# Embedding tower on one core: ids spread by matmuls, hot tables regrouped, grams and layer 1 in alternating eighths

## The chip, the cores and the metric

The kernel runs on 1 core of one Trainium2 chip. The metric is the device time of one execution in microseconds (us); lower is better.

## What is computed

512 samples, each with 26 ids and a dense vector of 128. Every id picks a row of 128 floats from its own table; the 27 vectors of a sample (dense first) are multiplied pairwise, and the 351 products go with the dense vector (twice) into three layers.

```python
e = jnp.stack([tbl_0[ids[:, 0]], ..., tbl_25[ids[:, 25]]], axis=1)      # (512, 26, 128)
combined = jnp.concatenate([dense[:, None, :], e], axis=1)              # (512, 27, 128)
interactions = jnp.einsum('bfd,bgd->bfg', combined, combined)
flat = interactions[:, iu, ju]                                          # upper triangle, 351
h = jnp.concatenate([dense, flat, dense], axis=1)                       # (512, 607)
h = jnp.maximum(h @ W_top1 + b_top1, 0.0)                               # 512
h = jnp.maximum(h @ W_top2 + b_top2, 0.0)                               # 256
y = h @ W_top3                                                          # 1
```

The tables have 1000 rows (12 of them), 1250, 12500 or 125000 rows. All data is fp32.

## The kernel before

The batch is cut into 4 tiles of 128 samples. The aim of the first part is an array `xT` with the embedding dimension on the partitions and, for each sample, its 27 vectors side by side. It is filled in two ways.

*Cold tables.* GpSimd issues one indirect DMA for each table and tile (L315), 62 in all: 17 for each of tiles 0 and 1, 14 for each of tiles 2 and 3. TensorE transposes them in groups of up to four (`features`, L441 to L449, stages F), through the two PSUM banks `pA`, and ScalarE or VectorE copies them on (L209).

*Hot tables.* The 12 tables of 1000 rows are looked up by matmul. They go in six pairs ("duos"); the first nine tables serve all four tiles, the last three only tiles 2 and 3. A pair takes 8 steps (stages H, 48 in all). In one step VectorE compares the ids, which lie on every partition in `idb`, with a row number (`one_hot`, L380 to L387), which gives a matrix of zeros and ones; TensorE multiplies 128 rows of each table by it (L435), once with the rounded upper part of the table (`tab_hi`, made by ScalarE, L332) and once with the rest (`tab_lo`, made by VectorE, L377): 4 matmuls in a step, of 512 columns where all tiles are served and 256 where two are. One-hots are made three steps ahead, in a ring of four. The pairs use three PSUM areas of two banks each in turn (`pGG`, `pZZ`, `pHH`), and are copied to `xT` after their eighth step (`evacuate_hot`, L192 to L203). The ids reach `idb` by broadcast DMAs of 512, 384 or 256 KB (`load_ids`, L266), in SyncE's queue between the table transfers; the first of them is ahead of the first table piece.

*Then, for each tile:* G, the grams (L467): for each sample a matmul of its 27 vectors with themselves, 32 columns of the array wide, 4 samples side by side, in two halves of 64 matmuls, which the profile shows as 128 passes each; P, the products transposed (L479); Z, transposed again onto the partitions (L492); 1, layer 1 (L507), 16 matmuls of 128 by 128, shown as 32 passes; 2, layer 2 (L518), 16 passes; 3, layer 3 (L527). PSUM: grams and layer 1 share the two halves of `pGG`, Z, layer 2 and layer 3 share `pZZ`, F and P share `pA`. Every stage is followed by a copy or relu on ScalarE (first half) and VectorE (second half).

The order of the work is written out by hand: `BEHIND_STEP` says which stage follows a hot step, and `PLAN` lists all that comes from step 40 on (L77 to L81). Every engine walks through the same list in order, and does its own part of each stage. TensorE starts with 14 matmuls of the identity (28 passes, L532) as a warm-up.

```python
PLAIN = 40
PLAN = ("H40 H41 H42 H43 F2:1 G0:0 G1:0 H44 H45 P:0 F3:1 H46 Z:0 H47 F4:1 1:0 G0:1 2:0 G1:1 3:0 "
        "F0:2 P:1 F1:2 Z:1 F2:2 1:1 F3:2 G0:2 2:1 G1:2 3:1 F0:3 P:2 F1:3 Z:2 F2:3 1:2 F3:3 "
        "G0:3 2:2 G1:3 3:2 P:3 Z:3 1:3 2:3 3:3")
```

Of the kernel before, what the change touches and what calls it, by code (L numbers as in the profile page):

```python
# [5 lines left out]
B, D, NS = 512, 128, 26  # L6
# [10 lines left out]
HOT = tuple((f, 0) for f in (3, 5, 6, 10, 11, 12, 13, 16, 20)) + tuple((f, 2) for f in (21, 22, 25))  # L17
# [12 lines left out]
class Duo:  # L30


    def __init__(self, k):
        pair = HOT[2 * k:2 * k + 2][::-1]
        self.tables = tuple(f for f, _ in pair)
        self.first = tuple(first for _, first in pair)
        self.slot = NF - 2 - 2 * k
        self.col0 = tuple(P * first for first in self.first)
        self.width = tuple(B - c for c in self.col0)
        self.at = (0, self.width[0])  # L40
        self.cols = sum(self.width)
        self.copies = 1 if self.first[0] == self.first[1] else 2
        self.needed = min(self.first)
# [27 lines left out]
TAB_RING, PART_RING, OH_RING = 5, 3, 4  # L71
# [18 lines left out]
def schedule():  # L90
    for q in range(PLAIN):
# [20 lines left out]
A_USES = uses(lambda what, n, v: [(n, v % 2)] if what == "F" else [(0, v % 2), (1, (v + 1) % 2)] if what == "P" else [])  # L112
G_USES = uses(lambda what, n, v: [(n, n)] if what == "G" else [(0, 0), (1, 1)] if what == "1" else [])
# [15 lines left out]
def build(nc, ids_p, hot_ids, hot_tab, tables, dense_t, W1p, W1d, W2p, small, out):  # L129
# [3 lines left out]
    with ExitStack() as ctx:  # L133
# [13 lines left out]
        idb = sb("idb", [P, ID0[ND]], i32)  # L147
# [25 lines left out]
        pHot = [pGG, pZZ, pHH]  # L173
        pY = pZ[0][0:1, P:2 * P]
# [3 lines left out]
        s_idb = [sem(f"s_idb{k}") for k in range(ND)]  # L178
# [6 lines left out]
        g_full, g_free = [sem("g_full0"), sem("g_full1")], [sem("g_free0"), sem("g_free1")]  # L185
        s_first = sem("s_first")
# [5 lines left out]
        def evacuate_hot(eng, copy, k, which):  # L192
            d = DUOS[k]
            eng.wait_ge(s_step, HC * (k + 1))
            if d.copies == 1:
                t0 = d.first[0]
                copy(xs[:, t0:, :, d.slot:d.slot + 2],
                     pHot[k % 3][:, :].rearrange("p (f t c) -> p t c f", f=2, t=NT)[:, t0:, :, :]).then_inc(s_hot[k], 1)
            else:
                t0 = d.first[which]  # L200
                copy(xs[:, t0:, :, d.slot + which],  # L201
                     pHot[k % 3][:, which * 512 + d.col0[which]:(which + 1) * 512].rearrange("p (t c) -> p t c", c=P)
                     ).then_inc(s_hot[k], 1)  # L203
# [61 lines left out]
        def _(sp):  # L265
            def load_ids(k):  # L266
                sp.dma_start(idb[:, ID0[k]:ID0[k + 1]],
                             hot_ids[0, ID0[k]:ID0[k + 1]].partition_broadcast(P)).then_inc(s_idb[k], 16)
# [332 lines left out]
```

## Time and profile before

| | |
|---|---|
| timed runs, median (lowest to highest of 3) | 117.72 us (117.66 to 119.01) |
| profiled execution: its time | 118.04 us |
| profiled execution: its span | 116.2 us |
| busy: TensorE matmul, weight load | 99.9 us (86%), 84.6 us (73%) |
| busy: VectorE, ScalarE, GpSimd | 59.4 us (51%), 40.3 us (35%), 63.4 us (55%) |
| DMA | 16.02 MB, mean 138 GB/s; near 390 GB/s from 8 to 20 us |
| mean granted TensorE clock | 0.984 of full speed |
| costliest TensorE groups, busy | L435 in three areas, some 67 us; L507 15.2; L467 13.8; L448 10.0; L518 8.2 |

Times are microseconds from the span's start. PE is TensorE, PEld its weight loads, DVE VectorE, ACT ScalarE, POOL GpSimd, SP SyncE. Matmuls are pipelined and their ends are modelled: durations overlap, so the distance between two starts is what one costs. What stands in brackets behind a row is how long the engine was idle before it and what ended that; "issue" is a wait for nothing that the profile shows.

### The profile page before, as it was taken

To read this page: it belongs to the slowest core of one execution; us is meant where nothing else is said; L and a number is where in the kernel's file an instruction comes from. 1 tells how busy PE (TensorE), PEld (TensorE's weight loads), DVE (VectorE), ACT (ScalarE), POOL (GpSimd) and SP (SyncE) were. 2 spreads that over 40 slices of the span, in tenths; PEclk is the share of its full clock that TensorE was granted. 3 is DMA by queue.
4 is the path that set the end of the run, shared out by engine and by line. 5 is a ranking of instruction groups with operands and counts; after the bars stand their busy time and mean duration, and the time that the engine had idled before them with its cause. 6 is when DMAs were issued, how large, how long until landed. Compare 5 with 4: busy or idle time off the path is not lost.

```text
span 116.2 us, 3559 instructions
## 1 busy us (share of the span) xinstructions
PE 99.9 (86%) x1558; PEld 84.6 (73%) x1558; DVE 59.4 (51%) x107; ACT 40.3 (35%) x75; POOL 63.4 (55%) x69
## 2 busy tenths in 40 slices
PE   4957999999999969988898999579888898885992
PEld 4945778878888758767778889358787587863980
DVE  0019999999999499999233221223201332033020
ACT  5025357624830677820105313043211532123210
POOL 2777877777777777777777777777700000000000
PEclk9997699999999999999999999999999999999999
DMA  2999999999999952221512122112110000000000
GB/s 73 190 384 391 391 391 344 269 365 266 241 345 380 383 192 58 61 51 45 138 49 73 45 51 66 52 45 73 48 28 0 6 6 0 6 0 6 0 0 1
DMA packets 6049, 16.02 MB, mean 138 GB/s; under 512 B 1745, under 2 KB 2001, under 8 KB 5938
## 3 DMA queue, kind: packets, MB, share of 16 engines
q1 hardware_dynamic: 4050, 11.73, 31.1%
q0 software_dynamic: 1984, 4.07, 12.2%
q8 instruction: 12, 0.20, 0.7%
q14 instruction: 3, 0.02, 0.1%
HBM read 15.52 MB, written 0.00 MB: 134 GB/s over the span
## 4 chain that ended last, share of the span: by engine, by line
PE 70%; DVE 13%; issue 6%; DMA 5%; ACT 3%; SPq 1%; DVEq 0%
PE pGG L507 13%; PE pGG L435 13%; PE pGG L467 12%; PE pHH L435 8%; DVE onehot L386 8%; PE pZZ L518 7%; PE pZZ L435 6%; PE pA L448 5%; DMA tab<-in_hot_tab 5%; DVE tab_lo L377 3%; PE pA L479 2%; PE pZZ L492 2%; PE pZZ L527 2%; ACT xT L209 1%; DVE xT L201 1%
## 5 line engine op out<-in xcount | busy, mean ns | idle before, releaser
L315 POOL DMA_INDIRECT rows<-in_tbl,idx x62 | 62.6, 1009 | 20.0 <-issue 18.6
L386 DVE TENSOR_SCALAR onehot<-idb,row_of 128x1024 fp32r<-128x1024 int32 (+2 forms) x48 | 31.6, 710 | 0.0
L332 ACT CAST tab_hi<-tab 128x1024 fp32r<-128x1024 f32 (+2 forms) x14 | 13.0, 933 | 19.5 <-DMA tab<-in_hot_tab 18.3
L377 DVE TENSOR_TENSOR tab_lo<-tab,tab_hi 128x1024 fp32r<-128x1024 f32 (+2 forms) x14 | 14.9, 1066 | 9.0 <-ACT tab_hi L332 9.0
L467 PE MATMUL pGG<-xT 128*32 128x28 f32 x1024 | 13.8, 196 | 3.6 <-issue 1.3
L435 PE MATMUL pGG<-onehot,tab_hi 128*128 128x512 f32 x32 | 13.9, 435 | 3.0 <-DVE onehot L386 3.0
L467 PEld LDWEIGHTS pGG<-xT 128*32 128x32 f32 x1024 | 11.6, 109 | 6.2 <-issue 5.2
L507 PE MATMUL pGG<-zT,w 128*128 128x128 f32 x128 | 15.2, 277 | 0.9 <-ACT zT L243 0.6
L507 PEld LDWEIGHTS pGG<-zT,w 128*128 128x128 f32 x128 | 14.6, 192 | 1.8 <-ACT zT L243 1.4
L435 PE MATMUL pGG<-onehot,tab_lo 128*128 128x512 f32 x32 | 13.5, 422 | 0.0
L435 PE MATMUL pZZ<-onehot,tab_hi 128*128 128x512 f32 (+1 forms) x32 | 11.8, 380 | 0.2 <-DVE onehot L386 0.2
L448 PE MATMUL pA<-ident,rows 128*128 128x128 f32 x62 | 10.0, 277 | 1.9 <-issue 1.6
L435 PE MATMUL pZZ<-onehot,tab_lo 128*128 128x512 f32 (+1 forms) x32 | 11.5, 365 | 0.0
L435 PE MATMUL pHH<-onehot,tab_hi 128*128 128x512 f32 (+1 forms) x32 | 10.7, 349 | 0.4 <-DVE onehot L386 0.4
L209 ACT COPY xT<-pA 128x512 f32<-128x512 f32 (+1 forms) x12 | 7.8, 647 | 7.9 <-PE pA L448 7.9
L435 PEld LDWEIGHTS pGG<-onehot,tab_hi 128*128 128x128 f32 x32 | 6.5, 204 | 5.4 <-DVE tab_lo L377 3.5
L372 DVE TENSOR_SCALAR h<-pGG,sm 128x128 f32<-128x128 f32 x8 | 2.4, 347 | 15.4 <-PE pGG L507 15.4
L435 PE MATMUL pHH<-onehot,tab_lo 128*128 128x512 f32 (+1 forms) x32 | 10.3, 336 | 0.0
L448 PEld LDWEIGHTS pA<-ident,rows 128*128 128x128 f32 x62 | 7.3, 140 | 3.8 <-issue 2.1
L518 PE MATMUL pZZ<-h,w 128*128 128x128 f32 x64 | 8.2, 281 | 0.0
L219 ACT COPY gram<-pGG 128x448 f32<-128x448 f32 x4 | 2.1, 532 | 16.6 <-PE pGG L467 16.6
L518 PEld LDWEIGHTS pZZ<-h,w 128*128 128x128 f32 x64 | 7.5, 191 | 0.1
(41 smaller groups left out, 90.4 us busy)
## 6 DMA issues: line engine op xcount, KB each, us to landing
tab<-in_hot_tab SPq DMA_DIRECT2D x11, 512.0 KB, 12.5
idb<-in_hot_ids SPq DMA_DIRECT2D x4, 512.0 KB, 10.0
rows<-in_tbl,idx POOLq DMA_INDIRECT x62, 5.4
w<-in_W1p SPq DMA_DIRECT2D x1, 768.0 KB, 17.4
wd<-in_W1d SPq DMA_DIRECT2D x1, 512.0 KB, 11.8
w<-in_W2p SPq DMA_DIRECT2D x1, 512.0 KB, 18.7
idb<-in_hot_ids SPq DMA_DIRECT2D x1, 384.0 KB, 19.5
tab<-in_hot_tab SPq DMA_DIRECT2D x2, 128.0 KB, 6.0
```

The costliest lines, as they stand in the source:

```text
L209: copy(xs[:, t, :, COLD0 + i:COLD0 + i + count], pA[j][:, 0:count * P].rearrange("p (f c) -> p c f", f=count)).then_inc(a_free[j], 1)
L315: pool.indirect_dma_start(rows[:, ROW0[t] + i, :], None, tables[f], bass.IndirectOffsetOnAxis(ap=idx[:, t, f:f + 1], axis=0)).then_inc(s_r ...
L332: copy(tab_hi[:, h % PART_RING, c:e, :, :], tab[:, h % TAB_RING, c:e, :, :]).then_inc(s_hi, 1)
L372: return nc.vector.tensor_scalar(dst, src, bias, 0.0, ALU.add, ALU.max)
L377: nc.vector.tensor_tensor(tab_lo[:, h % PART_RING, c:e, :, :], tab[:, h % TAB_RING, c:e, :, :], tab_hi[:, h % PART_RING, c:e, :, :].bitcas ...
L386: nc.vector.tensor_scalar(onehot[:, q % OH_RING, 0:DUOS[k].cols], idb[:, ID0[k]:ID0[k + 1]], row_of[:, c:c + 1], None, ALU.is_equal).then_ ...
L435: last = mm(pHot[k % 3][:, i * 512 + d.col0[i]:(i + 1) * 512], buf[:, q // HALF % PART_RING, c % HALF, i, :], onehot[:, q % OH_RING, d.at[ ...
L448: last = tr(pA[j][:, f * P:(f + 1) * P], rows[:, ROW0[t] + i + f, :], ident[:, :])
L467: last = mm(pG[j][q * WIDE:(q + 1) * WIDE, i * NA:(i + 1) * NA], xT[:, t, c:c + WIDE], xT[:, t, c:c + NA], start=True, stop=True)
L479: last = tr(pA[j][:, i * P:(i + 1) * P], gram[:, n * NM:(n + 1) * NM, :].rearrange("p m g -> p (m g)"), ident[:, :])
L507: last = mm(pG[half][:, i * P:(i + 1) * P], w1[:, m, n * P:(n + 1) * P], zT[:, m, t, :], start=(m == 0), stop=(m == NM - 1))
L518: last = mm(pZ[n][:, 0:P], w2[:, k, n * P:(n + 1) * P], h1[:, k, :], start=(k == 0), stop=(k == H1 // P - 1))
```

## The change

- `HOT`: tables 3, 5, 6, 10, 11, 12, 13, 16 for all tiles, and 20, 21, 22, 25 for tiles 1 to 3. So four pairs are 2 x 512 columns wide and two are 2 x 384; cold gathers are 18 for tile 0 and 14 for each other tile, 60 in all. The pairs use the areas in the order `pGG`, `pZZ`, `pHH`, `pGG`, `pHH`, `pZZ`.
- The broadcast DMAs of ids are gone. VectorE converts the ids `idx` and the identity to fp32r; a new stage I on TensorE multiplies, for each table and tile, the column of ids (repeated to 128 columns, as the stationary operand) by the identity, into the banks `pA`; ScalarE (for the first pair ScalarE and VectorE) copies the result to `idb`, now fp32 and a ring of three. The stages are I:0 before the first hot step, then behind steps 2, 10, 18, 26 and 34.
- The queue: ids, then six halves of tables at once (the ring is 6), then the rest.
- Layer 1 writes into `pHH` instead of `pGG`, layer 3 too. G, layer 1 (now L) come in eighths (16 gram matmuls, 2 layer 1 matmuls), layer 2 (M) in quarters; layer 3 is Y. Grams of tile 0 stand between hot steps 34 to 41, the grams of tiles 1 and 2 between eighths of layer 1, those of tile 3 between the later eighths of layer 1 and the quarters of layer 2. Z:0 waits for the copy of the last pair.

```diff
-HOT = tuple((f, 0) for f in (3, 5, 6, 10, 11, 12, 13, 16, 20)) + tuple((f, 2) for f in (21, 22, 25))
+HOT = tuple((f, 0) for f in (3, 5, 6, 10, 11, 12, 13, 16)) + tuple((f, 1) for f in (20, 21, 22, 25))
...
+DUO_BANKS = (0, 1, 2, 0, 2, 1)
...
-TAB_RING, PART_RING, OH_RING = 5, 3, 4
+TAB_RING, PART_RING, OH_RING, IDB_RING = 6, 3, 4, 3
...
-BEHIND_STEP = {9: "F0:0", 14: "F1:0", 19: "F2:0", 24: "F3:0", 26: "F4:0", 31: "F0:1", 36: "F1:1"}
-PLAIN = 40
...
+BEHIND_STEP = {2: "I:1", 7: "F0:0", 10: "I:2", 12: "F1:0", 17: "F2:0", 18: "I:3", 22: "F3:0", 26: "I:4", 27: "F4:0"}
+PLAIN = 32
+PLAN = ("H32 H33 H34 I:5 G0:0 H35 G1:0 H36 F0:1 G2:0 H37 G3:0 H38 G4:0 H39 F1:1 G5:0 H40 G6:0 H41 G7:0 H42 H43 "
+        "P:0 H44 F2:1 H45 H46 H47 F3:1 F0:2 Z:0 "
+        "L0:0 G0:1 L1:0 G1:1 L2:0 G2:1 L3:0 G3:1 L4:0 G4:1 L5:0 G5:1 L6:0 G6:1 L7:0 G7:1 M0:0 M1:0 M2:0 M3:0 "
+        "P:1 F1:2 Y:0 F2:2 Z:1 F3:2 "
+        "L0:1 G0:2 L1:1 G1:2 L2:1 G2:2 L3:1 G3:2 L4:1 G4:2 L5:1 G5:2 L6:1 G6:2 L7:1 G7:2 M0:1 M1:1 M2:1 M3:1 "
+        "P:2 F0:3 Y:1 Z:2 F1:3 F2:3 "
+        "L0:2 L1:2 L2:2 F3:3 L3:2 G0:3 L4:2 G1:3 L5:2 G2:3 L6:2 G3:3 L7:2 G4:3 M0:2 G5:3 M1:2 G6:3 M2:2 G7:3 M3:2 "
+        "P:3 Y:2 Z:3 L0:3 L1:3 L2:3 L3:3 L4:3 L5:3 L6:3 L7:3 M0:3 M1:3 M2:3 M3:3 Y:3")
+PARTS = 8
...
 def schedule():
+    yield "I", 0, 0
...
+        pH = [pHH[:, 0:512], pHH[:, 512:1024]]
+        pY = pH[0][0:1, 0:P]
...
+        def evacuate_ids(eng, copy, k, part):
+            d = DUOS[k]
+            j, use = A_USES["I", k, part]
+            eng.wait_ge(a_full[j], use + 1)
+            if k >= IDB_RING:
+                eng.wait_ge(s_oh, HC * (k - IDB_RING + 1))
+            copy(idb[:, k % IDB_RING, d.at[part]:d.at[part] + d.width[part]],
+                 pA[j][:, 0:d.width[part]]).then_inc(a_free[j], 1)
...
             sp.dma_start(idx[:, :, :], ids_p[:, :, :]).then_inc(s_idx, 16)
-            load_ids(0)
-            load_half(0)
-            load_half(1)
-            load_ids(1)
-            load_half(2)
+            for h in range(TAB_RING):
+                load_half(h)
             sp.dma_start(dT[:, :], dense_t[:, :]).then_inc(s_dT, 16)
...
-            high_parts(0)
-            high_parts(1)
+            high_part(0)
+            evacuate_ids(act, copy, 0, 0)
+            for i in range(1, len(splits_of(0)) + 1):
+                high_part(i)
...
+            dve.wait_ge(s_const, 3)
+            copy(ident_r[:, :], ident[:, :]).then_inc(s_idr, 1)
+            dve.wait_ge(s_idx, 16)
+            copy(idr[:, :, :], idx[:, :, :]).then_inc(s_idr, 1)
+            evacuate_ids(dve, copy, 0, 1)
...
+            def ids_to_partitions(k):
+                if k == 0:
+                    pe.wait_ge(s_idr, 2)
+                d = DUOS[k]
+                for part, f in enumerate(d.tables):
+                    j, use = A_USES["I", k, part]
+                    if use:
+                        pe.wait_ge(a_free[j], use)
+                    for t in range(d.needed, NT):
+                        last = mm(pA[j][:, (t - d.needed) * P:(t - d.needed + 1) * P],
+                                  idr[:, t, f:f + 1].to_broadcast([P, P]), ident_r[:, :], start=True, stop=True)
+                    last.then_inc(a_full[j], 1)
...
+                count = NG // PARTS
+                for g in range(part * count, (part + 1) * count):
                     for q in range(4):
...
+                else:
+                    pe.wait_ge(s_hot[5], 1)
...
+                i, m0 = sub // 2, sub % 2 * NM // 2
+                n = half * UH + i
+                for m in range(m0, m0 + NM // 2):
+                    last = mm(pH[half][:, i * P:(i + 1) * P], w1[:, m, n * P:(n + 1) * P], zT[:, m, t, :],
+                              start=(m == 0), stop=(m == NM - 1))
```

## Rows read from the trace of the kernel before

**Rows 1.** Windows by stage: start:end us, length, busy us and (instructions) per engine

```profile
9.50:43.77 34.27, 33.37 (x146) 26.57 (x146) 32.69 (x44) 17.05 (x18) 26.38 (x26) 0.95 0.99 327
...
54.36:59.63 5.27, 4.82 (x257) 3.86 (x257) 1.55 (x4) 0.53 (x1) 4.05 (x5) 1.00 0.40 103
...
64.44:79.71 15.27, 12.85 (x332) 11.01 (x332) 3.60 (x11) 4.04 (x13) 11.58 (x13) 1.00 0.21 54
...
94.25:107.55 13.30, 10.65 (x321) 9.44 (x322) 2.96 (x10) 3.39 (x11) 0.00 (x0) 1.00 0.01 4
```

**Rows 2.** Chain that ended last, 18.85 to 25.75 us: start us, us, what

```profile
20.66 0.44 PE pA L448 x4
21.10 4.65 PE pZZ L435 x20
```

**Rows 3.** Timeline, VectorE: start us, us, what (xcount merged) [idle before]

```profile
19.76 2.85 DVE L386 TENSOR_SCALAR onehot<-idb,row_of 128x1024 fp32r<-128x1024 int32 x4
...
22.53 1.21 DVE L377 TENSOR_TENSOR tab_lo<-tab,tab_hi 128x1024 fp32r<-128x1024 f32 x1
```

**Rows 4.** Timeline, the first 10 us

```profile
1.62 5.81 PE L532 MATMUL pA<-ident 128*128 128x128 f32 x28 [1.62 <-POOL ident L310]
...
8.26 0.42 DVE L377 TENSOR_TENSOR tab_lo<-tab,tab_hi 128x256 fp32r<-128x256 f32 x1 [7.37 <-ACT tab_hi L332]
...
8.60 0.75 DVE L386 TENSOR_SCALAR onehot<-idb,row_of 128x1024 fp32r<-128x1024 int32 x1
...
9.50 0.47 PE L435 MATMUL pGG<-onehot,tab_hi 128*128 128x512 f32 x1 [2.07 <-DVE onehot L386]
```

**Rows 5.** Groups by form, copies out of PSUM: busy us, mean ns

```profile
L209 DVE COPY xT<-pA 128x512 f32<-128x512 f32 x3 | 2.1, 690 | 0.0
...
L197 ACT COPY xT<-pHH 128x1024 f32<-128x1024 f32 x1 | 1.4, 1417 | 0.0
...
L197 ACT COPY xT<-pHH 128x512 f32<-128x512 f32 x1 | 0.8, 795 | 0.3 <-PE pHH L435 0.3
```

**Rows 6.** Windows, with PEclk, the granted clock

```profile
10.20:13.40 3.20, 3.20 (x10) 2.41 (x9) 3.20 (x6) 1.05 (x1) 2.59 (x3) 0.50 1.04 386
```

**Rows 7.** Timeline, TensorE's weight loads, layer 1 of tile 2

```profile
94.22 3.65 PEld L507 LDWEIGHTS pGG<-zT,w 128*128 128x128 f32 x32 [0.33 <-ACT zT L243]
```

**Rows 8.** Timeline, TensorE, hot step 30

```profile
41.83 0.47 PE L435 MATMUL pGG<-onehot,tab_hi 128*128 128x512 f32 x1 [0.90 <-DVE onehot L386]
```

**Rows 9.** Timeline, TensorE, hot step 44 after tile 0's grams

```profile
59.56 0.39 PE L435 MATMUL pHH<-onehot,tab_hi 128*128 128x256 f32 x1
59.79 0.28 PE L435 MATMUL pHH<-onehot,tab_lo 128*128 128x256 f32 x1
59.90 0.27 PE L435 MATMUL pHH<-onehot,tab_hi 128*128 128x256 f32 x1
```

**Rows 10.** Timeline, TensorE: grams, layer 2, grams of tile 2

```profile
84.79 1.28 PE L467 MATMUL pGG<-xT 128*32 128x28 f32 x128 [1.06 <-DVE xT L209]
...
86.00 2.05 PE L518 MATMUL pZZ<-h,w 128*128 128x128 f32 x16
...
87.98 0.64 PE L467 MATMUL pGG<-xT 128*32 128x28 f32 x50
...
89.05 0.86 PE L467 MATMUL pGG<-xT 128*32 128x28 f32 x78 [0.43 <-issue]
```

**Rows 11.** Timeline, TensorE: pair transposes, second transposes, layer 1 of tile 3

```profile
104.71 0.95 PE L479 MATMUL pA<-ident,gram 128*128 128x128 f32 x7 [0.40 <-issue]
...
106.38 0.61 PE L492 MATMUL pZZ<-ident,zs 128*96 128x128 f32 x4 [0.72 <-ACT zs L238]
...
107.55 3.81 PE L507 MATMUL pGG<-zT,w 128*128 128x128 f32 x32 [0.56 <-ACT zT L243]
```

**Rows 12.** Chain that ended last, its last piece

```profile
114.39 0.26 ACT dT L365
```

**Rows 13.** Timeline, TensorE, first features of tile 2

```profile
75.76 0.66 PE L448 MATMUL pA<-ident,rows 128*128 128x128 f32 x4 [1.57 <-issue]
```

More of the change, by code:

```diff
@@ L41, in __init__ @@
         self.cols = sum(self.width)
-        self.copies = 1 if self.first[0] == self.first[1] else 2
-        self.needed = min(self.first)
+        self.needed = self.first[0]
+        assert self.first[0] == self.first[1]
 DUOS = [Duo(k) for k in range(NH // 2)]
 ND = len(DUOS)
-ID0 = [sum(d.cols for d in DUOS[:k]) for k in range(ND + 1)]
 STEPS = ND * HC
+DUO_BANKS = (0, 1, 2, 0, 2, 1)
+BEFORE = [max([i for i in range(k) if DUO_BANKS[i] == DUO_BANKS[k]], default=None) for k in range(ND)]
 NM = 4
@@ L104, in uses @@
     for what, t, n in schedule():
-        for part, j in parts_of(what, n, sum(count)):
+        for part, j in parts_of(what, t, n, sum(count)):
             out[what, t, part] = (j, count[j])
@@ L190, in build, with evacuate_hot @@
         s_out = sem("s_out")
-        def evacuate_hot(eng, copy, k, which):
+        def evacuate_hot(eng, copy, k):
             d = DUOS[k]
+            t0 = d.needed
             eng.wait_ge(s_step, HC * (k + 1))
[L195 to L203, printed above, removed]
+            copy(xs[:, t0:, :, d.slot:d.slot + 2],
+                 pHot[k][:, :].rearrange("p (f t c) -> p t c f", f=2, t=NT)[:, t0:, :, :]).then_inc(s_hot[k], 1)
         def evacuate_features(eng, copy, t, n):
@@ L345, in _ @@
                     if n % HC == 1 and n > HC:
-                        evacuate_hot(act, copy, n // HC - 1, 0)
+                        evacuate_hot(act, copy, n // HC - 1)
                     if n == STEPS - 1:
-                        evacuate_hot(act, copy, ND - 1, 0)
+                        evacuate_hot(act, copy, ND - 1)
+                elif stage == "I" and t:
+                    for part in range(2):
+                        evacuate_ids(act, copy, t, part)
                 elif stage == "F" and ((t, n) in ON_SCALAR or A_USES["F", t, n][0] == 0):
                     evacuate_features(act, copy, t, n)
-                elif stage == "G" and n == 0:
+                elif stage == "G" and n == PARTS // 2 - 1:
                     evacuate_gram(act, copy, 0, t)
@@ L356, in _ @@
                     evacuate_zT(act, copy, 0, t)
-                elif stage == "1":
+                elif stage == "L" and n == PARTS // 2 - 1:
                     if t == 0:
@@ L401, in _ @@
                         low_part(splits_of(n // HALF + 2)[0])
-                    if n % HC == 1 and n > HC and DUOS[n // HC - 1].copies == 2:
-                        evacuate_hot(dve, copy, n // HC - 1, 1)
                     if n == 41:
@@ L408, in _ @@
                     evacuate_features(dve, copy, t, n)
-                elif stage == "G" and n == 1:
+                elif stage == "G" and n == PARTS - 1:
                     evacuate_gram(dve, copy, 1, t)
@@ L414, in _ @@
                     evacuate_zT(dve, copy, 1, t)
-                elif stage == "1":
+                elif stage == "L" and n == PARTS - 1:
                     if t == 0:
@@ L418, in _ @@
                     evacuate_layer1(dve, relu, 1, t)
-                elif stage == "2":
+                elif stage == "M" and n == 3:
                     evacuate_layer2(dve, relu, 1, t)
@@ L428, in hot @@
                 d = DUOS[k]
-                if c == 0 and k >= 3:
-                    pe.wait_ge(s_hot[k - 3], DUOS[k - 3].copies)
+                if c == 0 and BEFORE[k] is not None:
+                    pe.wait_ge(s_hot[BEFORE[k]], 1)
                 pe.wait_ge(s_lo, splits_before(q))
@@ L511, in layer2, with layer1 @@
[L511 to L521 removed]
+            def layer1(t, part):
+                half, sub = divmod(part, PARTS // 2)
+                if part == 0:
+                    if t == 0:
+                        pe.wait_ge(s_w1, 16)
+                        pe.wait_ge(s_wdd, 16 * NM)
+                        pe.wait_ge(s_zd, 16)
+                        pe.wait_ge(s_hot[4], 1)
+                    for j in range(2):
+                        pe.wait_ge(z_free[j], t + 1)
+                    if t:
+                        pe.wait_ge(s_yr, t)
+                if t and sub == 0:
+                    pe.wait_ge(h_free[half], t)
+                i, m0 = sub // 2, sub % 2 * NM // 2
[3 more added lines that the diff above has]
+                              start=(m == 0), stop=(m == NM - 1))
+                if sub == PARTS // 2 - 1:
+                    last.then_inc(h_full[half], 1)
@@ new lines, in layer2 @@
+            def layer2(t, part):
+                half, n = divmod(part, H2 // P)
+                if t == 0 and part == 0:
+                    pe.wait_ge(s_w2, 16)
+                if n == 0:
+                    pe.wait_ge(h_free[half], t + 1)
+                for k in range(half * UH, (half + 1) * UH):
+                    last = mm(pZ[n][:, 0:P], w2[:, k, n * P:(n + 1) * P], h1[:, k, :],
+                              start=(k == 0), stop=(k == H1 // P - 1))
+                if half:
+                    last.then_inc(l2_full[n], 1)
```

163 lines of the change are left out of this document (66 added, 97 removed).

## The prediction

> **What bounds the kernel now.** I read the page's busy shares first, then windows cut at the kernel's stages, then the chain of waits, then TensorE's own timeline. The page gives TensorE 86% of the span and VectorE 51%, which alone proves little. The windows do more: from 9.50 to 43.77 us (hot steps 0 to 31) TensorE is busy 33.4 of 34.3 us and VectorE 32.7; from 64.44 us, where the first layer 1 starts, TensorE stays at 80 to 84% and VectorE falls to a quarter [rows 1]. Which of the two binds the hot stage? The chain says TensorE alone between 18.85 and 38.18 us: 4.65 us for 20 matmuls of 512 columns (0.23 each, 0.93 a step of four), then 0.44 for four transposes [rows 2]. VectorE needs for four steps four one-hots and a low part, 19.76 to 23.74, under 4.0 us [rows 3]; TensorE needs 3.7 without and 4.1 with transposes. So TensorE binds, VectorE is just behind, and work added to TensorE there lengthens the stage.
>
> The profiled execution took 118.04 us for a span of 116.2, so 1.84 lie around it; the median of the runs is 117.72. All sums are made in the profiled execution, and the difference is then put on the median.
>
> **The start.** TensorE's warm-up ends at 7.43 us and hot step 0 starts at 9.50, since the first table piece stands in the queue behind 512 KB of ids and its low part starts at 8.26 [rows 4]. The change takes those ids away and puts in a chain. The warm-up stays ahead of the id matmuls in TensorE's order, so these start at 7.5; eight passes of 128 columns (0.112 each, below) fill the second bank by 8.4, VectorE sees it near 8.6 and copies its 512 columns in 0.69, as it does that shape now [rows 5], to 9.3. Behind that copy on VectorE stand the first low part, 0.42, and the first one-hot, up to 0.75 [rows 4]; hot step 0 waits for both and starts at 10.55: **+1.05**. After 2 us without work TensorE ran 3.2 us, from 10.20, at a granted 0.50 (1.2 GHz) [rows 6]; the new idle stretch, 8.4 to 10.5, is as long, so I leave this as it is.
>
> **Hot steps 0 to 31, before 34.27 us.** The id matmuls of table pairs 1 to 4 are 8 + 8 + 8 + 6 = 30 passes. The trace has no matmul whose stationary operand is one column repeated. The nearest row is layer 1's passes, of the same 128 by 128: 32 weight loads in 3.65 us, so one each 0.112 [rows 7]. Below it, half of that, if a repeated column loads for nothing; above it, the warm-up's 0.21 (28 in 5.81 us [rows 4]). I take 0.112, the same shape: +3.4. One more cold table in tile 0: +0.1. The wait in step 30, 0.90 us and 0.15 of the tail of the matmul before it, for a one-hot that stood behind a late table piece [rows 8], goes, as 2.75 MB of ids no longer share the queue: -1.05. What is late next? VectorE's 4.0 us for four steps lie inside TensorE's 4.1 to 4.5; ScalarE, which gets the ids' copies, was busy 17 of 34 us [rows 1]. Result 36.7 us: step 31 ends at **47.25**, not 43.77.
>
> **Hot steps 32 to 47 with tile 0's grams.** Both last pairs are now 384 columns wide. 512 columns take 0.23 us [rows 2], 256 take 0.11 to 0.12 (59.79 to 59.90 [rows 9]), so 0.175, a step 0.70, 16 of them 11.2. The last id matmuls 0.67, three feature groups 1.32, the pair transposes 0.95. A burst of 128 gram passes takes 1.28 us with 0.20 for the last, a gram's own mean on the page: 8.5 ns a pass when nothing is late [rows 10], 0.26 for an eighth (32 passes). But each change between the 32-column grams and full-width matmuls costs: the last gram of that burst starts at 84.79 + 1.28 - 0.20 = 85.87, layer 2 at 86.00, 0.12 more than a pass; and the 16 passes of layer 2 take 1.98 us to the next gram, where 16 x 0.112 = 1.79 would do, 0.19 more [rows 10]. A trip out and back costs **0.31 us**. Hot matmuls pay it too: the first of 256 columns after grams takes 0.23 to the next, not 0.11 [rows 9]. So an eighth between hot steps costs 0.26 + 0.33 = 0.59, eight cost 4.7; before, tile 0's grams took 5.27 in one piece, slowly [rows 1], so spreading them gains 0.6. The sum is 18.85, and step 47 ends near **66.1** (before 64.2). Then the second transposes of tile 0 must wait for the hot copy of the last pair, which now lies in their bank: 0.80 us for 512 columns, 1.42 for 1024 [rows 5], so 1.1 for 768 and 0.1 for the way; only 0.67 us of features cover it. From their start to layer 1 it is 106.38 to 107.55, 1.17 us, where nothing stands between [rows 11]; hot step 47 used to. Layer 1 of tile 0: 66.1 + 1.2 + 1.17 = **68.5**, not 64.44. Its weights hang on VectorE's sum behind step 41 (near 60 us) and four transfers; they keep some 8 us.
>
> **Layer 1 with grams, tiles 0 to 2.** One pair of eighths: grams 0.26 + 0.12, four full passes 0.45 + 0.19, together 1.03; eight are 8.25, and layer 2 1.9: 10.15 us a block. The old order would need 3.74 + 1.21 + 1.98 + 1.21 = 8.1 with nothing late. But things were late: waits of 1.06 (for features) and 0.43 us [rows 10] and of 1.57 us [rows 13], the last two put down to issue alone: TensorE had no instruction, though nothing held it. Spreading takes these away. Between blocks: pair transposes 0.76, a feature group that waits for ScalarE's copies of its bank until 1.3, layer 3, a feature group to 2.7, then second transposes and 1.17 to layer 1: 3.87 us, for tile 2 3.65. Layer 1 starts at 68.5, 82.5 and 96.3. The last block has three unmixed eighths of layer 1 first and mixes the last grams with layer 2: 10.75 with 0.2 of waiting for features. Then 0.4 of waiting for the last gram copy, which one eighth of layer 2 doesn't cover, and 104.71 to 107.55, 2.84, from pair transposes to layer 1 [rows 11]. Layer 1 of tile 3 starts at 110.3. From first to last layer 1 it is 41.8 us, before 43.1: the mixing gives 1.3. From there nothing changes: 7.1 us to the end of the last copy at 114.65 [rows 12], and 1.55 to the span's end.
>
> **Sum.** 116.2 + 1.05 (start) + 2.4 (steps 0 to 31) + 0.6 (from there to layer 1, 21.25 against 20.67) - 1.3 = 118.95; with 1.84 around it 120.8, 2.75 over 118.04. On the median: **120.5 us**.
>
> **Two rules weighed.** The rows show 0.31 us for a trip out and back [rows 10]. The Trainium skill (TensorEngine Tiling (Array Packing), Key Properties) has it that a change of tiling mode drains TensorE; the trace agrees, and the rule speaks against a change that makes 32 such trips where there were 7. Without drains the sum would be near 113. The rows show waits for issue of 0.43 and 1.57 us in dense code [rows 10, 13]. The Trainium skill (Runtime: NRT & Kernel Launch, Instruction fetch mechanics) calls the crossing of a block of instructions mostly hidden; if these waits are something else and stay, the sum would be 122.8.
>
> **The rivals.** (1) *The switches cost little in short bursts.* There are 25 more trips; at nothing each the time is 120.5 - 25 x 0.31 = 112.8. Below 0.2 us a trip it isn't slower than before, below 0.1 it is over 2% faster. For it: no idle time is marked at a switch. Against: both distances above, at every switch seen. (2) *The hot stage takes the ids lightly*: 36 passes at 0.056 save 2.0, a start at full clock 0.5: 118.0. Against: no pass with its own weights in the trace is under 0.109. (3) *Instructions come too slowly for the mixed blocks as well.* From 54.36 to 75.76 some 1,200 instructions of TensorE went in 21.4 us, 56 in a us; the 576 of a mixed block would take 10.3 instead of 8.25, three times: 126.5. Against: tile 0's grams alone got 512 in 5.27 us [rows 1], 97 in a us. (4) *Repeated columns load slowly*, 0.21 a pass: 124. (5) *It doesn't do what it says*: 60 gathers for 62 save GpSimd 2.5 us, but TensorE waits for none of them; nothing comes of that part.
>
> **How the numbers follow.** Forecast 0.47, its own range 118.5 to 122.5, for 0.05 us on each of 25 trips and 1 us on each stage; (1) 0.15, (2) 0.22, (3) 0.10, (4) 0.06. Two per cent, about what a measurement tells from no change, are 115.4 and 120.1. Slower: 0.38 of the forecast, 0.02 of (2), (3) and (4): 0.56. Faster: two thirds of (1), 0.10. Within: 0.34. The range 116.0 to 124.0 leaves out most of (1) and (3).
>
> **What would show it.** Hot step 0 near 10.5 us, step 31's end near 47, id passes 0.11 apart; layer 1 at 68.5, 82.5, 96.3 and 110.3; a pair of eighths each 1.03 us; no issue wait over 0.3 us after 68 us. A pair at 0.75 us would be rival (1) and overturn the forecast; layer 1 of tile 0 before 65 us would make the hot stage wrong.

## The result and the profile after

The changed kernel takes **119.16 us** (median), the kernel before 117.83 beside it on the same chip; the ratio is **1.018, 95% interval 1.013 to 1.023**. So it is slower, by some 2 us; the interval lies on both sides of 2%. The ratio compares the executions in the faster of the two states that this program has, 16 of the changed kernel's 20 (one of the other four took 202.11 us), and is therefore larger than that of the two medians. Predicted: 120.5, within 118.5 to 122.5. The profiled execution took 119.0 us for a span of 117.1 (before 118.04 for 116.2). All times below are from the spans' starts. First the busy times of the changed kernel, from its page:

```profile
PE 107.2 (92%) x1600; PEld 91.2 (78%) x1600; DVE 62.2 (53%) x109; ACT 45.0 (38%) x85; POOL 62.5 (53%) x67
```

TensorE is 7.3 us busier than before, the span only 0.9 longer: the gaps were closed, but with work that wasn't there before. Where that work is, the chain of waits of the changed kernel shows (start, length, what). L571 is the warm-up, L466 the id matmuls, L258 the copies of ids, L400 the one-hots, L389 the low parts, L451 the hot matmuls, L477 features, L497 grams, L545 layer 1, L557 layer 2, L510 pair transposes, L525 second transposes:

```profile
1.62 4.95 PE pA L571 x28
6.57 0.86 PE pA L466 x8
...
7.45 0.69 DVE idb L258
...
8.44 0.74 DVE onehot L400
...
16.62 2.09 PE pGG L451 x8
...
63.97 1.11 ACT xT L209
...
65.21 0.63 PE pZZ L525 x4
...
66.42 0.68 PE pHH L545 x4
67.11 0.39 PE pGG L497 x32
67.49 0.64 PE pHH L545 x4
...
75.02 1.98 PE pZZ L557 x16
...
80.54 0.50 issue
81.03 0.68 PE pHH L545 x4
...
104.78 0.64 PE pZZ L557 x4
105.42 0.16 issue
105.58 0.96 PE pA L510 x7
...
108.44 3.81 PE pHH L545 x32
...
115.28 0.26 ACT dT L377
```

The rhythm of the mixed blocks is to be read off it: 0.39 for 32 gram passes, 0.64 for 4 passes of layer 1, 1.03 together, and again. Four full passes in a row take 0.45, 32 gram passes 0.26: the other 0.32 is the trip. A change between kinds of work that are all 128 columns wide costs nothing that can be seen: the eight id passes between hot steps take 0.84 us, 0.105 each. Against the rows of before: the long waits for issue inside the work of TensorE [rows 10, 13] are gone. Its own list of waits has two put down to issue, of 0.16 us (at 105.42) and 0.20 (at 107.07). The chain's 0.50 at 80.54, and one of 0.36 at 108.07, stand before a first eighth of layer 1, where TensorE's timeline names ScalarE's copy of `zT`. Layer 1 of tile 3 starts at 108.44 instead of 107.55 [rows 11]. The first hot matmul starts at 9.32, before at 9.50 [rows 4], although it now waits for a chain of matmul, copy, low part and one-hot. Windows of the changed kernel by stage (start:end, length, busy and instructions per engine, granted clock, DMA share, GB/s), hot steps 0 to 31, 32 to 47, tile 1's mixed block:

```profile
9.30:45.15 35.85, 35.50 (x177) 29.15 (x178) 34.19 (x45) 20.21 (x26) 27.93 (x26) 1.00 0.71 231
45.15:63.97 18.82, 18.70 (x347) 16.53 (x347) 14.04 (x24) 7.12 (x13) 14.48 (x15) 1.00 0.25 66
66.42:75.02 8.60, 8.49 (x289) 7.13 (x289) 0.27 (x2) 1.16 (x3) 6.50 (x7) 1.00 0.23 57
```

The hot stage has become 1.6 us longer [rows 1], with TensorE busy for 99% of it, and its clock column says 1.00 where it said 0.95.

### The profile page after: what moved, and what is told of

The parts are those of the page before. It is cut to its first block, busy times and chain, and to the rows that moved or that the text cites. A ratio compares the mean times of both kernels' runs of the same rounds, so it can differ in the third digit from the quotient of the medians.

```text
span 117.1 us, 3657 instructions
## 1 busy us (share of the span) xinstructions
PE 107.2 (92%) x1600; PEld 91.2 (78%) x1600; DVE 62.2 (53%) x109; ACT 45.0 (38%) x85; POOL 62.5 (53%) x67
## 4 chain that ended last, share of the span: by engine, by line
PE 84%; DVE 8%; ACT 3%; issue 3%; POOL 0%; POOLq 0%
PE pHH L545 15%; PE pHH L451 12%; PE pZZ L451 12%; PE pGG L497 11%; PE pGG L451 8%; PE pZZ L557 7%; PE pA L477 6%; PE pA L571 4%; DVE onehot L400 4%; PE pA L466 3%; DVE tab_lo L389 3%; PE pA L510 2%; PE pHH L566 2%; PE pZZ L525 2%; ACT xT L209 1%
## 5 line engine op out<-in xcount | busy, mean ns | idle before, releaser
L400 DVE TENSOR_SCALAR onehot<-idb,row_of 128x1024 fp32r<-128x1024 f32 (+1 forms) x48 | 33.8, 738 | 3.0 <-PE pZZ L451 1.5
L545 PE MATMUL pHH<-zT,w 128*128 128x128 f32 x128 | 20.1, 291 | 1.7 <-ACT zT L249 1.1
L545 PEld LDWEIGHTS pHH<-zT,w 128*128 128x128 f32 x128 | 16.0, 191 | 3.0 <-ACT zT L249 1.5
L384 DVE TENSOR_SCALAR h<-pHH,sm 128x128 f32<-128x128 f32 x8 | 2.4, 347 | 26.0 <-PE pHH L545 26.0
L497 PEld LDWEIGHTS pGG<-xT 128*32 128x32 f32 x1024 | 11.3, 111 | 5.1 <-issue 2.0
L497 PE MATMUL pGG<-xT 128*32 128x28 f32 x1024 | 14.8, 195 | 0.3
L451 PE MATMUL pGG<-onehot,tab_hi 128*128 128x512 f32 x32 | 13.0, 407 | 2.2 <-DVE onehot L400 2.2
L389 DVE TENSOR_TENSOR tab_lo<-tab,tab_hi 128x1024 fp32r<-128x1024 f32 (+2 forms) x14 | 14.9, 1066 | 0.0
L451 PE MATMUL pGG<-onehot,tab_lo 128*128 128x512 f32 x32 | 12.5, 391 | 0.0
L451 PE MATMUL pHH<-onehot,tab_hi 128*128 128x512 f32 (+1 forms) x32 | 12.4, 387 | 0.0
L451 PE MATMUL pZZ<-onehot,tab_hi 128*128 128x512 f32 (+1 forms) x32 | 12.4, 386 | 0.0
L451 PE MATMUL pHH<-onehot,tab_lo 128*128 128x512 f32 (+1 forms) x32 | 11.7, 365 | 0.0
L451 PE MATMUL pZZ<-onehot,tab_lo 128*128 128x512 f32 (+1 forms) x32 | 11.7, 364 | 0.0
L216 ACT COPY xT<-pA 128x512 f32<-128x512 f32 (+1 forms) x11 | 6.6, 601 | 10.9 <-PE pA L477 10.8
L477 PE MATMUL pA<-ident,rows 128*128 128x128 f32 x60 | 9.2, 275 | 0.7 <-ACT zs L244 0.7
L451 PEld LDWEIGHTS pGG<-onehot,tab_hi 128*128 128x128 f32 x32 | 6.0, 188 | 4.4 <-DVE tab_lo L389 2.0
L557 PE MATMUL pZZ<-h,w 128*128 128x128 f32 x64 | 9.0, 286 | 0.0
L477 PEld LDWEIGHTS pA<-ident,rows 128*128 128x128 f32 x60 | 7.1, 140 | 2.2 <-ACT zs L244 1.2
L258 ACT COPY idb<-pA 128x512 f32<-128x512 f32 (+1 forms) x11 | 5.6, 560 | 6.6 <-PE pA L466 6.6
L557 PEld LDWEIGHTS pZZ<-h,w 128*128 128x128 f32 x64 | 7.7, 191 | 0.2
```

What stands on the lines that cost most here:

```text
L216: copy(xs[:, t, :, COLD0 + i:COLD0 + i + count], pA[j][:, 0:count * P].rearrange("p (f c) -> p c f", f=count)).then_inc(a_free[j], 1)
L258: copy(idb[:, k % IDB_RING, d.at[part]:d.at[part] + d.width[part]], pA[j][:, 0:d.width[part]]).then_inc(a_free[j], 1)
L389: nc.vector.tensor_tensor(tab_lo[:, h % PART_RING, c:e, :, :], tab[:, h % TAB_RING, c:e, :, :], tab_hi[:, h % PART_RING, c:e, :, :].bitcas ...
L400: nc.vector.tensor_scalar(onehot[:, q % OH_RING, 0:DUOS[k].cols], idb[:, k % IDB_RING, 0:DUOS[k].cols], row_of[:, c:c + 1], None, ALU.is_e ...
L451: last = mm(pHot[k][:, i * 512 + d.col0[i]:(i + 1) * 512], buf[:, q // HALF % PART_RING, c % HALF, i, :], onehot[:, q % OH_RING, d.at[i]:d ...
L477: last = tr(pA[j][:, f * P:(f + 1) * P], rows[:, ROW0[t] + i + f, :], ident[:, :])
```

## The experiments

Two theories stood after the result. A: a trip between grams (32 columns wide) and full-width matmuls costs 0.31 us, and the 32 of them eat most of what mixing gives; fewer trips are faster, none is best. B: unmixed grams run out of instructions, so mixing is worth its trips. And for the first part: ids by matmul cost the hot stage what their passes take, or (rival) less. Ratios are to the kernel before, run on the same chip; "beside the change" is the difference to its 119.16. The regrouping of the hot tables and the longer table ring were not run by themselves.

**Tiles 1 to 3 sorted.** All of layer 1, then all grams, then layer 2; the work is the same.

```diff
-"L0:0 G0:1 L1:0 G1:1 L2:0 G2:1 L3:0 G3:1 L4:0 G4:1 L5:0 G5:1 L6:0 G6:1 L7:0 G7:1 M0:0 ..."
+"L0:0 L1:0 L2:0 L3:0 L4:0 L5:0 L6:0 L7:0 G0:1 G1:1 G2:1 G3:1 G4:1 G5:1 G6:1 G7:1 M0:0 ..."
```

> The changed kernel with the eighths of tiles 1 to 3 sorted: all of layer 1, then all grams, then layer 2 (18 to 21 trips between gram and full-width matmuls fewer; tile 0 stays mixed). Theory (each trip out and back costs 0.31 us): the time falls by 21 x 0.31 = 6.5 us to about 113, less what the dense bursts give back in waits for issue (at most some 2 us, as before the change): 112.5 to 115, ratio to the kernel before 0.955 to 0.975. Rival (switches cost nothing, what costs is the hot stage): the same 119 as the changed kernel, or more by the returned issue waits.

Measured: **121.14 us, 1.031** (1.024 to 1.037), slower than the change, where 112.5 to 115 had been expected. Theory A in this form fell. The chain of this kernel, the grams of tiles 1, 2 and 3:

```profile
74.37 1.15 issue
...
85.78 1.40 PE pGG L497 x93
87.19 1.94 issue
89.12 1.09 PE pGG L497 x72
...
99.73 1.81 PE pGG L497 x119
101.54 2.08 issue
103.62 0.71 PE pGG L497 x49
104.33 3.32 PE pZZ L557 x16
```

256 gram passes take 4.4 to 5.2 us where 2.2 would do at 8.5 ns each. In the middle TensorE stands for 1.2 to 2.1 us, and no engine and no transfer of data releases it. Windows of the same kernel, from one long wait to the next, then the last burst, then layer 2 behind it:

```profile
75.45:87.22 11.77, 10.82 (x250) 9.68 (x251) 3.19 (x10) 3.45 (x12) 4.89 (x6) 1.00 0.14 36
89.10:101.56 12.46, 12.07 (x379) 11.13 (x378) 3.98 (x11) 3.92 (x12) 0.00 (x0) 1.00 0.01 4
...
99.75:104.33 4.58, 2.50 (x257) 2.36 (x257) 0.61 (x2) 0.53 (x1) 0.00 (x0) 1.00 0.01 4
104.33:107.64 3.31, 3.31 (x17) 3.31 (x18) 0.62 (x1) 0.37 (x1) 0.00 (x0) 0.56 0.02 5
```

What does move is instructions. The page counts, in a DMA queue of its own, the transfers that bring them: 13 of 16 KB. Where nothing else moves, they can be seen one by one. Here are the traffic in the 40 slices of the span (from the 30th slice on 5 GB/s, over a slice of 2.98 us, are one such block) and the row of that queue, then two windows at the stop in tile 3:

```profile
GB/s 61 279 295 379 414 337 309 297 223 370 389 80 59 52 54 44 44 71 47 49 135 63 49 65 51 44 71 44 0 5 5 0 5 5 0 5 0 5 0 1
...
q8 instruction: 13, 0.21, 0.7%
```

```profile
101.00:101.25 0.25, 0.25 (x51) 0.25 (x40) 0.00 (x0) 0.25 (x1) 0.00 (x0) 1.00 0.23 66
101.25:103.50 2.25, 0.29 (x35) 0.18 (x23) 0.00 (x0) 0.28 (x1) 0.00 (x0) 1.00 0.00 0
```

66 GB/s for 0.25 us are 16 KB. The block starts at 101.25, TensorE runs dry at 101.54 and goes on at 103.62, 2.4 us after the block's start. The other two stops of this kernel end 2.4 and 2.5 us after a block's start (86.71 and 73.02). A pass is two instructions, a weight load and a matmul. Counted in the trace together with the instructions of TensorE's sequencer, 512 lie between the ends of the first and the second stop and 768 between those of the second and the third: two and three blocks of 256. The long stops of other kernels stand on the same grid: those of 1.57 and 0.43 us before the change [rows 13, 10], that of 1.19 in the next run, that of 1.05 in halves. They end 2.4 to 2.9 us after a block's start, and the 256 instructions before each, stop included, take 3.2 to 3.8 us. So TensorE waits there for the next block of its instructions. The Trainium skill (Runtime: NRT & Kernel Launch, Instruction fetch mechanics) has instructions arrive in blocks of 256, the crossing mostly hidden. The blocks are as it says. The crossings are hidden, but for 0.1 us, in the changed kernel's mixed code, and cost 1.2 to 2.1 us in these dense bursts. Mixed code isn't safe from them: the kernel with ids by DMA, below, stops for 0.58 us within an eighth of grams of tile 2, 2.2 us after a block's start. Why that block came late isn't shown.

The stops make 5.2 of the 7.7 us that the three bursts lose. Most of the rest is lost in tile 1, where gathers run beside the grams; why the passes are slower there no run separates.

The second price is in the last row of the windows: after the wait in tile 3 layer 2 ran at a granted 0.56, 16 passes in 3.3 us instead of 2.0. After the waits of 1.15 and 1.94 us in the same execution the granted clock stayed at 1.00. By these prices the three tiles should cost 7.7 + 1.3 - 21 x 0.31 = 2.5 us more than in the changed kernel; from the first layer 1 to the last it is 43.7 us against 42.0, 1.7 more.

**Tile 0's grams in one piece** behind step 41, the other tiles as changed.

```diff
-PLAN = ("H32 H33 H34 I:5 G0:0 H35 G1:0 H36 F0:1 G2:0 H37 G3:0 H38 G4:0 H39 F1:1 G5:0 H40 G6:0 H41 G7:0 H42 H43 "
+PLAN = ("H32 H33 H34 I:5 H35 H36 F0:1 H37 H38 H39 F1:1 H40 H41 G0:0 G1:0 G2:0 G3:0 G4:0 G5:0 G6:0 G7:0 H42 H43 "
```

> The changed kernel with tile 0's eight gram eighths in one piece behind hot step 41. Theory (0.33 us for each trip between hot steps and grams): 7 trips fewer, -2.3 us, less what a burst of 512 instructions loses to late instructions (5.27 us for it before the change where 2.2 would do): between -2.3 and +0.8 us on 119, so 116.7 to 120. Rival (the slow grams of tile 0 before were not due to the burst but to the transfers beside them, which are over now): the full -2.3.

Measured: **121.02 us, 1.027** (1.021 to 1.034), above the 116.7 to 120 expected. The burst lasts from 53.71 to 59.56, 5.85 us, the longest wait in it 1.19. Eight eighths cost 4.7, so the spread pays here too, but there is more behind the burst; windows of this kernel, the second half of the burst and then the hot steps:

```profile
56.00:60.00 4.00, 2.37 (x106) 2.04 (x107) 0.06 (x1) 0.53 (x1) 3.08 (x4) 0.94 0.45 120
60.00:66.00 6.00, 6.00 (x32) 5.87 (x31) 3.52 (x9) 0.67 (x4) 4.47 (x6) 0.76 0.19 45
```

From 59.49 on, hot matmuls of 384 columns run at half speed for about 3.4 us (mean grant 0.76 over six). Here too the burst that ran out of instructions cost its wait and then the clock.

**Quarters and halves in tiles 1 to 3**, 12 and 18 trips fewer than the change.

```diff
-"L0:0 G0:1 L1:0 G1:1 L2:0 G2:1 L3:0 G3:1 ..."
+"L0:0 L1:0 G0:1 G1:1 L2:0 L3:0 G2:1 G3:1 ..."            quarters
+"L0:0 L1:0 L2:0 L3:0 G0:1 G1:1 G2:1 G3:1 ..."            halves
```

> The changed kernel with layer 1 and grams of tiles 1 to 3 alternating in quarters: 4 trips a tile instead of 8, bursts of 64 gram passes (128 instructions) between 8 full-width passes. Theory A (two terms: 0.31 us a trip, and a stall when a dense burst runs past the instructions that are there; bursts up to one block of 256 instructions are safe): 12 trips fewer, -3.7 us, 115.3 to 116, ratio 0.98 to 0.99. Theory B (the stall comes back as soon as bursts are longer than an eighth): 119 or more. Theory C (trips cost nothing in net): 119.

> The same in halves, bursts of 128 gram passes (256 instructions), 2 trips a tile. Theory A: 18 trips fewer, -5.6 us, but one stall of 1 to 2 us in each tile comes back, as each burst pair needs two blocks of instructions in some 5 us: 115 to 118. Theory B: 119 to 121, toward the 121.1 of the fully sorted order.

Measured: quarters **115.99 us, 0.986** (0.978 to 0.994), halves **116.72 us, 0.990** (0.985 to 0.996). Quarters' chain, first tile 1's block, then tile 2's:

```profile
67.72 0.89 PE pGG L497 x52
68.61 1.09 PE pHH L545 x8
...
73.83 0.93 PE pGG L497 x63
...
83.90 0.69 PE pGG L497 x50
84.58 1.09 PE pHH L545 x8
...
105.79 2.25 PE pHH L545 x18
```

In tile 2 a pair of quarters takes 1.78 us, two pairs of eighths 2.06: a trip is 0.28. In tile 1 the four gram quarters take 0.89 to 1.05, 1.0 us more in all; gathers run there, as in the sorted kernel. So 12 x 0.31 less and 1.0 more, -2.7, as between the two profiled executions (119.0 and 116.27); from the first layer 1 to the last it is 39.2 us against 42.0, -2.8. In halves a gram burst of 1.22 us when nothing is late took 2.48 once, of it a wait of 1.05, and 1.9 to 2.15 in tile 1. That profiled execution, with 117.95 us, is the longest of its ten and also starts at half clock, so its pieces can't be added up to the median. Quarters and halves are not told apart: their intervals overlap. Each theory holds on its side: trips cost, and long bursts run out of instructions.

How the sizes differ can be estimated from the rows. A pair of eighths is 72 instructions in 1.03 us, so a block of 256 lasts 3.7 us; a pair of quarters 144 in 1.78, 3.2 us; a pair of halves 288 in 3.20, 2.8 us; a burst without a break 512 in 2.2 us, 1.1 us. At the long stops a block took 3.2 to 3.8 us, so that much is about what the supply allows. By this estimate eighths just keep within it, quarters are at its edge (one stop of 0.13 us in tile 1, at 70.30), halves a little beyond, whole bursts far beyond.

**Every id matmul twice.** Stage I issues each pass a second time, 44 more; the result is the same.

```diff
-                    for t in range(d.needed, NT):
+                    for t in 2 * list(range(d.needed, NT)):
```

> The changed kernel with every id matmul issued twice (44 more passes, same output). Theory (TensorE binds the hot stage, so each pass costs its 0.112 us): 44 x 0.112 = +4.9 us, 124. Rival (VectorE or ScalarE binds it and the id passes lie beside them): under +1.5 us, under 120.7.

Measured: **123.17 us, 1.046** (1.040 to 1.052), 4.0 beside the change. A stage of 8 passes takes 0.84 us in the chain, one of 16 takes 1.73, so 0.11 a pass and 4.9 for 44. The rival is out. About half of the 0.9 that doesn't show is time that TensorE loses to VectorE in steps 0 to 5 of the changed kernel: from 9.32 to 16.62 it had 6 x 0.93 + 0.84 = 6.4 us of work in 7.3. In this kernel steps 0 to 7 with their id stage take 9.80 us instead of 9.39, though they hold 0.89 us more of passes. The rest stays open.

**Ids by broadcast DMA again**, the rest as changed.

```diff
-        idb = sb("idb", [P, IDB_RING, 2 * B])
+        idb = sb("idb", [P, ID0[ND]], i32)
...
+            def load_ids(k):
+                sp.dma_start(idb[:, ID0[k]:ID0[k + 1]],
+                             hot_ids[0, ID0[k]:ID0[k + 1]].partition_broadcast(P)).then_inc(s_idb[k], 16)
...
-                elif stage == "I":
-                    ids_to_partitions(t)
```

> The changed kernel with its ids again spread by broadcast DMAs (regrouped tables, alternation and all else as changed). Theory: the 44 id passes leave TensorE, -4.0 to -4.9 us in all with the start; up to 1.3 us comes back as waits for late tables: 115 to 116.5. Rival (the DMA queue with 2.75 MB more binds the hot stage, so that the id matmuls pay for themselves): 118.5 or more.

Measured: **117.02 us, 0.998** (0.993 to 1.002), 2.1 less than the change and above the 115 to 116.5 expected. Layer 1 of tile 0 starts 1.9 us earlier. The 36 id passes behind hot step 0, some 3.8 us at the spacing above, are gone; the rest came back. A window of this kernel, then its chain at the start and where the first grams of tile 0 begin:

```profile
9.62:13.00 3.38, 3.38 (x8) 2.62 (x9) 3.38 (x6) 1.05 (x1) 2.77 (x3) 0.53 1.03 388
```

```profile
4.19 9.83 DMA tab<-in_hot_tab
...
43.30 1.06 ACT tab_hi L343
44.36 1.35 ACT xT L207
...
46.10 0.45 PE pGG L491 x29
```

A table piece, in the queue with the ids, lands at 14.02, and what hangs on it ends last: step 7 is done at 19.25, in the changed kernel at 18.71, with eight id passes more. That is 1.4 us back. TensorE also starts at half clock (0.53), as the kernel before did [rows 6], and its first matmuls take 1.5 us longer for it. But that is not the price: the kernel further down with ids by DMA, quarters and the swapped area waits for the same piece, also 9.83 us, starts at full clock and is through step 7 at 19.09. The other 0.5 us comes back because the first grams now come before ScalarE has made the copy of the fourth pair, which stands behind the upper part of a table.

**The last pair's area.** The last two pairs swap their areas, so that tile 0's second transposes, in `pZZ`, don't wait for the last copy.

```diff
-DUO_BANKS = (0, 1, 2, 0, 2, 1)
+DUO_BANKS = (0, 1, 2, 0, 1, 2)
...
-        "P:0 H44 F2:1 H45 H46 H47 F3:1 F0:2 Z:0 "
+        "P:0 H44 F2:1 H45 H46 Z:0 H47 F3:1 F0:2 "
...
```

> The changed kernel with the last two pairs in each other's area: the last one lies where layer 1 will write, and the second transposes of tile 0 stand ahead of hot step 47. Theory (they waited for the hot copy of the last pair, and then 1.2 us bare latency to layer 1): layer 1 of tile 0 then starts some 1.2 us behind the end of step 47 instead of 2.5, which step 47's end itself comes 0.45 later: -0.8 to -1.3 us, 118. Rival (the wait is hidden by something else that is late): 119.

Measured: **118.76 us, 1.011** (1.006 to 1.016), by the ratios 0.8 less than the change, with overlapping intervals. The chain shows why it isn't more:

```profile
63.88 0.44 PE pZZ L525 x4
64.31 0.73 PE pHH L451 x4
...
65.06 1.10 ACT xT L209
66.17 0.35 issue
66.52 0.68 PE pHH L545 x4
```

The second transposes are out of the way, but layer 1 writes where the last pair was and waits for the same copy. It starts at 66.52, 0.1 later than in the changed kernel; the warm-up took 5.48 us in this execution, not 4.95, so what the edit itself gives is some 0.4 us.

**A shorter warm-up**, 4 matmuls instead of 14, so that the id matmuls start earlier.

```diff
-WARM_UP = 14
+WARM_UP = 4
```

> The changed kernel with 4 warm-up matmuls (8 passes) for 14 (28 passes). Theory (the warm-up, which ends at 6.6 us, holds the id matmuls back, whose ids are there at 2.9): the id matmuls start near 3.5, at half clock (0.21 a pass), the first hot step near 7 instead of 9.3: -2.3 us if the clock is full from then on, about 117; each us at half clock gives back 0.5. Rival (the clock stays low or falls, or VectorE, which makes one-hots from then on, is what binds the first 16 us): 118.5 to 121.

Measured: **117.85 us, 1.006** (1.001 to 1.011), 1.3 less, between the 117 of the theory and the 118.5 of the rival. Timeline of TensorE:

```profile
7.18 0.77 PE L451 MATMUL pGG<-onehot,tab_hi 128*128 128x512 f32 x1 [1.87 <-DVE onehot L400]
7.74 0.63 PE L451 MATMUL pGG<-onehot,tab_lo 128*128 128x512 f32 x1
...
11.28 0.40 PE L451 MATMUL pGG<-onehot,tab_hi 128*128 128x512 f32 x1
```

Step 0 starts 2.1 us earlier, but nine matmuls then follow 0.43 apart, twice their 0.23 (1.8 back); and TensorE so slowed no longer waits for VectorE (-0.9). Together -1.2, and layer 1 of tile 0 is 1.24 earlier, at 65.18.

**Put together.** Ids by DMA, quarters, the last pair's area; then the same with tile 0's grams in quarters too; then the same with ids by matmul and the short warm-up.

```diff
-PLAN = ("H32 H33 H34 G0:0 H35 G1:0 H36 F0:1 G2:0 H37 G3:0 H38 G4:0 H39 F1:1 G5:0 H40 G6:0 H41 G7:0 H42 H43 "
+PLAN = ("H32 H33 H34 H35 G0:0 G1:0 H36 F0:1 H37 G2:0 G3:0 H38 H39 F1:1 G4:0 G5:0 H40 H41 G6:0 G7:0 H42 H43 "
```

> Three edits at once: ids by broadcast DMAs (117.0 by itself), quarters, and the last pair's area swapped. If the three add up by theory A: 117.0 - 3.7 - 1.0 = 112.3, ratio to the kernel before 0.955. Rival (gains on one path don't add, as the gathers of tile 3 or the weights become late): 114.5 or more.

> The kernel with ids by DMA, quarters in tiles 1 to 3 and the swapped area (113.4), with quarters in tile 0 too, the first one step later. Theory: 4 trips fewer at 0.33 = -1.3 us, and most of the 0.9 us wait of the first grams for the fourth pair's copy goes: 111.2 to 112. Rival (one-hots of VectorE bind steps 32 to 47 once TensorE does less): 113 or more.

> The changed kernel with id matmuls kept, and quarters in all tiles, the swapped area and 4 warm-up matmuls. By the sums so far: 119.2 - 3.2 (quarters) - 0.6 (area) - 1.3 (tile 0) and - 2.3 if the short warm-up pays: 111.8; without that 114.1.

Measured: 113.36 us, 0.964 (0.958 to 0.970); **111.96 us, 0.948** (0.943 to 0.952); 113.98 us, 0.965 (0.960 to 0.969). The second beats both kernels of this case: 5% under the one before. It has four trips fewer in tile 0 (1.2 us by their price), and its first grams stand one hot step later, when the copy that they need is nearly there. Of the 1.8 us between the spans of the first two, 0.6 is neither: in the second's profiled execution the table piece wasn't late, and step 7 ends at 18.52, not 19.09. The third differs from the second in how the ids come alone, warm-up included: 2.0 us, and the spans 2.1.

The gains don't quite add up. The first is 1.1 over the 112.3 of its sum. For the third the sum, with the 1.3 that the short warm-up had given, is 112.8, and it is 1.2 over that. What takes these shares was not looked for.

## Why the prediction was right, and where it was not

**The sign, the price of a trip and that of an id pass held; two terms of the start were wrong, and the time came out 1.3 us too high.** The number alone decides little: 119.16 is as near to rival (2)'s 118.0 as to 120.5, and the ratio's interval lies across the 2% between "slower" and "within". The rows decide. Point by point:

- *The trip costs 0.31 us, a pair of eighths 1.03.* Measured 1.03 in all three blocks, but for one slow eighth in tile 1, and 0.28 a trip from the quarters. From the first layer 1 to the last 42.0 us, predicted 41.8. That is closer than its parts: the three distances are 14.6, 14.0 and 13.4 us, predicted 14.0, 13.8 and 14.0, and the misses cancel. Rival (1), cheap switches, is out: a pair would have taken 0.75. The Trainium skill (TensorEngine Tiling (Array Packing), Key Properties) says that a change of tiling mode drains TensorE; the trace agrees in that both changes of width cost time. The trip costs 0.28 to 0.31 here, and taking 12 away made the kernel faster. What TensorE does in that time the profile doesn't show.
- *The waits for issue go in mixed code.* They went: 0.20 at most is left in the changed kernel, and the mixed blocks of tiles 1 and 2 took 8.6 and 8.3 us, not 10.3. Rival (3) is out. The sorted kernel shows what the two long ones of before were: waits for a block of instructions.
- *Id passes 0.11 apart, on the path.* 8 in 0.84; doubling them cost 4.0 us, removing them gave 2.1 and a late table piece. Rivals (2) and (4) are out by the spacing; of (2) the full clock came true.
- *Hot steps 32 to 47.* 18.8 us, predicted 18.85; the second transposes waited for the last pair's copy, 1.11, as worked out.
- **The start was mis-sized**: +1.05 predicted, -0.18 measured. The id matmuls were put at 7.5, behind a warm-up of 5.81 us [rows 4]; in this execution it took 4.95. The same 28 passes took 5.81 in the kernel with the ids twice, 5.65 with ids by DMA and 6.02 in the fastest kernel: this length varies, and one row of it is no constant. That is 0.9 of the 1.2 us; the other 0.3 are steps behind it, taken a little too long. The kernel with the ids twice bears this out: its warm-up did take 5.81, and without its 0.89 us of extra passes step 0 would start at 10.15, not 10.55.
- **The half clock was assumed to stay**: "the new idle stretch is as long, so I leave this as it is". After 1.91 us of idle it did not fall here, which saves 1.6 us; VectorE, which then binds until 16.6, takes 0.9 of it back. Hot steps 0 to 31 took 35.8 us, not 36.7. It is also chance which of the two happens. Of the 20 timed executions of the changed kernel 7 have a mean granted clock of 0.986; they took 119.8 to 120.8 us. The 12 at 1.00 (without the one of 202.11) took 118.5 to 119.2. In the 7 the forecast of 120.5 is nearly met. Where in them the clock was low is not on record.
- Together -2.1 at the first layer 1 (66.42, predicted 68.5), +0.2 behind it: the span was 117.1, not 118.95.
- The 122.8 for waits that stay is counted from the profiled 120.8; on the median it would be 122.5.
- **One sentence reached too far**: "without drains the sum would be near 113". That sum takes trips as the only price of the order. Sorted work has hardly any trips and took 121.1, because dense grams run out of instructions: the issue waits had been taken from the old order [rows 10, 13], 2 us in all; the three sorted bursts lose 7.7 (5.2, 4.4 and 4.6 where 2.2 would do).

## What to carry to other kernels

Alternating two modes of TensorE has two prices that pull apart: every trip costs a fixed time, every dense burst risks a wait for instructions and then a slower clock. Price both and look for the size between; here eighths, quarters, halves and whole bursts gave 119.2, 116.0, 116.7 and 121.1 us. Count instructions as well as microseconds: what counts in this case is how long 256 of them last against the 3.2 to 3.8 us that the supply of the next 256 took. And before DMA traffic is replaced by matmuls, see which engine binds the stage: where TensorE is 97% busy [rows 1], 44 small passes more cost 4 us, while the 2.75 MB of transfers that they replace cost some 1.4 us, by one table piece that came late.

## What the hardware showed that was not expected

- Dense bursts of gram matmuls stop for 1.2 to 2.1 us with no releaser, also where no data moves. The stops lie whole multiples of 256 TensorE instructions apart (512 and 768 in the sorted kernel) and end 2.4 to 2.9 us after a 16 KB transfer of instructions has begun.
- After some of these stops the granted clock fell: after 2.08 us in the sorted kernel (0.56 over layer 2) and after 1.19 in tile 0's burst, but not after 1.15 and 1.94.
- How long TensorE had been idle doesn't tell at which clock the hot matmuls start. After 1.50 (the fastest kernel), 1.91 (the change) and 3.08 us (ids by DMA, quarters, swapped area) they went at full clock from the first; after 2.04 (halves), 2.07 (before [rows 4, 6]) and 2.35 us (ids by DMA) they didn't. The row of the longest:

```profile
9.56 0.47 PE L445 MATMUL pGG<-onehot,tab_hi 128*128 128x512 f32 x1 [3.08 <-DVE onehot L398]
```

- With the short warm-up the granted clock is on record as 1.00 while the matmuls go 0.43 apart, twice the 0.23 of full speed; what limits them there stays open.
